# Softmax of a cross-attention kernel: one negation per head in place of one per four heads, transposes of the probabilities by pairs of heads

### Which function is being tuned?

```python
q = (layernorm(x) @ Wq + bq)            # 16 heads of 128
k = ctx @ Wk + bk;  v = ctx @ Wv + bv   # 4 heads of 128, each used by 4 query heads
q, k = rmsnorm(q, qn_w), rmsnorm(k, kn_w)
scores = einsum('bhsd,bhed->bhse', q, k) / sqrt(128) + mask
probs = softmax(scores, axis=-1)
x = x + einsum('bhse,bhed->bhsd', probs, v) @ Wo
x = x + moe_ffn(layernorm(x))           # top-1 of 8 experts, and a shared expert
```

### What does the change do?

ScalarE waits for a negation before each exponential; VectorE negates each maximum by itself, that of head h - 1 behind the masking of head h, and the last one behind it alone; TensorE transposes tiles 0 and 1 for heads 0 and 1 and then for heads 2 and 3, with a wait for the normalization ahead of each pair, and announces each tile with its last head.

```diff
@@ ScalarE
                 if attend:
-                    act.wait_ge(negated, s + 1)
                     for h in range(G):
+                        act.wait_ge(negated, 4 * s + h + 1)
                         nc.scalar.activation(probs[:, h, :], probs[:, h, :], ACT.Exp, bias=neg_top[:, h:h + 1],
                                              accum_out=total[:, h:h + 1]).then_inc(exped, 1)
@@ VectorE
                         nc.vector.tensor_tensor_reduce(probs[:, h, :], score_ps[h % 2][0:S, 0:SE], mask_sb[:], 1.0, LOWEST,
                                                        ALU.add, ALU.max, top[:, h:h + 1]).then_inc(masked, 1)
+                    if attend and h > 0:
+                        negate(s, h - 1)
                 if attend:
-                    dve.wait_ge(masked, 4 * s + 4)
-                    nc.vector.tensor_scalar(neg_top, top, -1.0, None, ALU.mult).then_inc(negated, 1)
+                    negate(s, G - 1)
...
+            def negate(s, h):
+                dve.wait_ge(masked, 4 * s + h + 1)
+                nc.vector.tensor_scalar(neg_top[:, h:h + 1], top[:, h:h + 1], -1.0, None, ALU.mult).then_inc(negated, 1)
@@ TensorE
             def turn_p(s, g, tiles):
 
-                for t in tiles:
-                    wait(pe, pT_lo, 3 * s + t - 1)
-                    for h in range(G):
-                        last = nc.tensor.transpose(pT_ps[(3 * g + t) % 2][0:TK, h * S:(h + 1) * S],
-                                                   probs[:, h, t * TK:(t + 1) * TK], ident[0:S, 0:S])
-                    last.then_inc(p_turned, 1)
+                for heads in (range(G // 2), range(G // 2, G)):
+                    pe.wait_ge(p_normed, 4 * s + heads.stop)
+                    for t in tiles:
+                        if 0 in heads:
+                            wait(pe, pT_lo, 3 * s + t - 1)
+                        for h in heads:
+                            last = nc.tensor.transpose(pT_ps[(3 * g + t) % 2][0:TK, h * S:(h + 1) * S],
+                                                       probs[:, h, t * TK:(t + 1) * TK], ident[0:S, 0:S])
+                        if G - 1 in heads:
+                            last.then_inc(p_turned, 1)
...
                 if attend:
-                    pe.wait_ge(p_normed, 4 * s + 4)
                     turn_p(s, g, range(KT - 1))
```

### What did one profiled run look like?

How to read it: one execution, slowest core, us unless ns; L and a number is a source line. 1 busy time by engine, 2 the same in 40 slices (tenths; PEclk the granted TensorE clock), 3 DMA queues, 4 the chain that set the end, 5 groups by cost and what they waited for, 6 DMA issues and landing times.

```text
span 1472.7 us, 21603 instructions
## 1 busy us (share of the span) xinstructions
PE 1370.1 (93%) x6927; PEld 1143.2 (78%) x6927; DVE 1007.1 (68%) x2496; ACT 823.1 (56%) x2312; POOL 233.3 (16%) x251
## 2 busy tenths in 40 slices
PE   4899999999999999999999978999968997999990
PEld 3688888888888888888888856888857885777770
DVE  4687777777777778777777765333353335999993
ACT  4466666666666666666666653222132114999981
POOL 1122222222122221222222210000001111110003
PEclk9999999999999999999999988999978998999996
DMA  7006101110110110111010054544562224662146
GB/s 255 28 26 184 47 26 41 46 47 15 45 47 26 41 41 26 41 47 46 26 34 26 20 162 120 154 128 128 174 238 79 86 86 153 206 207 94 51 143 214
DMA packets 113649, 132.74 MB, mean 90 GB/s; under 512 B 38437, under 2 KB 77973, under 8 KB 112914
## 3 DMA queue, kind: packets, MB, share of 16 engines
q1 hardware_dynamic: 104050, 102.01, 22.3%
q0 software_dynamic: 6320, 23.07, 4.9%
q10 hardware_dynamic: 3168, 6.29, 1.2%
HBM read 90.98 MB, written 40.37 MB: 89 GB/s over the span
## 4 chain that ended last, share of the span: by engine, by line
PE 87%; DVE 4%; DMA 3%; ACT 2%; POOL 1%; issue 1%; ACTq 1%; SPq 1%; DVEq 0%; POOLq 0%
PE score_ps L277 11%; PE score_ps L279 10%; PE score_ps L278 10%; PE pT_ps L1250 6%; PE k_ps L277 6%; PE k_ps L279 6%; PE k_ps L278 6%; PE o_ps L277 4%; PE o_ps L279 4%; PE o_ps L278 4%; PE qv_ps L277 4%; PE qv_ps L278 4%; PE qv_ps L279 4%; PE turn_ps L1348 2%; PE turn_ps L1329 1%
## 5 line engine op out<-in xcount | busy, mean ns | idle before, releaser
L1055 ACT ACTIVATE probs<-probs,small 112x375 f32<-112x375 f32 x256 | 152.9, 600 | 77.3 <-DVE small L1153 77.3
L1149 DVE CUSTOM_DVE_ANT_0 probs<-score_ps,mask_sb 112x375 f32<-112x375 f32 x256 | 134.1, 545 | 72.7 <-PE score_ps L279 72.7
L371 DVE TENSOR_TENSOR chunk_lo<-expert_sb,chunk_hi 128x512 fp32r<-128x512 f32 x252 | 160.2, 685 | 13.3 <-ACT chunk_hi L366 13.2
L994 POOL TENSOR_TENSOR small<-small,minus_half 112x4 f32<-112x4 f32 x64 | 76.1, 1189 | 539.5 <-DVE small L1163 539.5
L366 ACT CAST chunk_hi<-expert_sb 128x512 fp32r x252 | 149.1, 621 | 22.2 <-issue 10.6
L1087 ACT CAST pT_hi<-pT_ps 125x448 fp32r<-125x448 f32 x192 | 96.6, 539 | 97.0 <-PE pT_ps L1250 97.0
L1218 DVE TENSOR_TENSOR pT_lo<-pT_ps,pT_hi 125x448 fp32r<-125x448 f32 x192 | 113.0, 616 | 13.6 <-ACT pT_hi L1087 13.3
L1250 PE MATMUL pT_ps<-ident,probs 112*125 112x112 f32 x768 | 109.1, 279 | 5.8 <-DVE probs L1178 3.8
L1250 PEld LDWEIGHTS pT_ps<-ident,probs 112*125 112x125 f32 x768 | 100.0, 191 | 17.5 <-DVE probs L1178 4.8
L277 PE MATMUL qv_ps<-wq_hi,xT_hi 128*112 128x512 f32 x256 | 107.0, 418 | 0.0
L278 PE MATMUL qv_ps<-wq_lo,xT_hi 128*112 128x512 f32 x256 | 102.3, 400 | 0.0
(11 more groups left out here) (193 smaller groups left out, 3520.3 us busy)
## 6 DMA issues: line engine op xcount, KB each, us to landing
attended<-o_sb SPq DMA_DIRECT2D x64, 224.0 KB, 2.4
at_raw<-attended SPq DMA_DIRECT2D x14, 1024.0 KB, 6.0
ctx_raw<-ctxT SPq DMA_DIRECT2D x16, 750.0 KB, 4.6
xs_rows<-zeros SPq DMA_DIRECT2D x1, 5376.0 KB, 22.5
block_in<-xs_rows SPq DMA_DIRECT2D x21, 256.0 KB, 3.1
y_rows<-y_out SPq DMA_DIRECT2D x21, 256.0 KB, 2.2
expert_sb<-expert_gate POOLq DMA_DIRECT2D x5, 1024.0 KB, 6.0
expert_sb<-expert_up POOLq DMA_DIRECT2D x5, 1024.0 KB, 5.8
```

The lines of the kernel that those rows point to most:

```text
L371: nc.vector.tensor_tensor(chunk_part[k % RING][1][:], chunk_of(held, k), chunk_part[k % RING][0][:].bitcast(F32), ALU.subtract).then_inc(c ...
L994: nc.gpsimd.tensor_tensor(q_rs, q_ms, minus_half[0:S, :], ALU.pow).then_inc(q_rsqrt, 1)
L1055: nc.scalar.activation(probs[:, h, :], probs[:, h, :], ACT.Exp, bias=neg_top[:, h:h + 1], accum_out=total[:, h:h + 1]).then_inc(exped, 1)
L1149: nc.vector.tensor_tensor_reduce(probs[:, h, :], score_ps[h % 2][0:S, 0:SE], mask_sb[:], 1.0, LOWEST, ALU.add, ALU.max, top[:, h:h + 1]).t ...
```

### What were the times without the change?

| | before |
|---|---|
| time, median of 3 runs | 1478.13 us (1478.01 to 1478.4) |
| profiled execution: its own time | 1474.43 us |
| its span | 1472.7 us |
| TensorE (PE) busy | 1370.1 us (93%) |
| VectorE (DVE) busy | 1007.1 us (68%) |
| ScalarE (ACT) busy | 823.1 us (56%) |
| L1055 exponential, x256 | 152.9 us busy, 600 ns each |
| L1250 transposes of probabilities, x768 | 109.1 us busy |
| idle of PE before L1250 from 60 to 895 us | 5.8 us (VectorE L1178 3.8, L1218 2.0) |
| idle of PE before L1348 (transposes of q) | 8.6 us in 4 waits, for VectorE L1128 |
| granted clock, 850 to 860 us | 0.83 of full speed |

### Did it help?

The kernel now needs 0.66% less time.

| | before | after |
|---|---|---|
| time, median of 4 runs | 1478.07 us (1477.14 to 1478.4) | 1468.13 us (1465.34 to 1471.15) |
| ratio, 95% interval | | 0.9934 (0.9912 to 0.9956) |
| profiled execution: time, span | 1474.43, 1472.7 us | 1471.15, 1469.4 us |
| TensorE busy, from 300 to 600 us | 300.00 us, 1629 matmuls | 300.00 us, 1637 matmuls |

The kernel became 9.9 us faster. The profiled executions differ by only 3.3 us: that of before was 3.6 us faster than the median of its kernel, that of after 3.0 us slower than its own. A handy mark is VectorE's bias add of q (L1139), once per slot.

A forecast was written before the change was run, and what follows sets the result against it. TensorE was taken as the bound mid-attention, so only the last batch could pay: mechanics of 2.1 to 2.2 us plus about half a microsecond of clock, 2.7 us in sum. Forecast 1475.4 us, between 1471.8 and 1479.2.

The forecast's parts named there:

- an earlier exponential buys nothing there: Middle of the attention phase, 300 to 600 us: TensorE is busy throughout and is the bound, so no gain.
- the first scaling of q come 0.8 us earlier: Last batch, first slot: exponentials no longer bind, GpSimd's 1.01 us power does; scaled q ends near 847.6, 0.8 us earlier.
- the later mean that I had charged with 0.15 us: Last batch, first slot: the mean comes later, so GpSimd's power starts some 0.15 us later.
- the pairs hide the 0.24 us wait behind the transposes of q: Last batch, first slot: half of the eight transposes run before the last normalization, hiding TensorE's 0.24 us wait for probabilities.
- shorter waits give back half a microsecond of clock: TensorE after the last batch's waits, mean clock 0.83 from 850 to 860 us: another half microsecond or so may return.
- the third and fourth slots of the last batch gain 0.2 and lose 0.15 us: Last batch, where a 2.28 us split of output weights lies on VectorE behind the negation: 0.2 us gained, 0.15 lost.
- The way to the slower side: 60 slots: 192 more negations and a late first tile delay splits, 0.1 us each; 6 us less the gain, 1481.4 us.

### Why was the prediction wrong: the saturated slots waited as well, and the clock was under-sized?

Measured is 1468.13 us against 1478.07, a gain of 9.9 us where 2.7 were predicted. The gain has two parts of known size. In the body of the attention phase, the slots before the last batch, TensorE lost time in 30 slots (those of the third and fourth key/value head, g = 2 or 3) because the last normalization of the probabilities came late; the change brought it forward and took 4.3 us out of the body (791.35 to 787.09 us). In the first two slots of the last batch the change took out 6.0 us (27.70 to 21.70 us): 2.0 us of waiting for the scaled q, 0.85 us of waiting behind that, and 3.1 us because TensorE's clock no longer fell to half behind the shorter wait.

With the change made in all batches but the last, the kernel took 1474.63 us, 3.3 us less than before. With the change made in the last batch alone it took 1474.67 us, also 3.3 us less: its two slots gave the 6.0 us, but 2.65 of them went in the body, where its one negation per four heads came 0.07 us later than in the kernel before. These are medians of 10 and 8 runs. Without the clock's share the second kernel would have gained next to nothing (6.0 - 3.1 - 2.65 = 0.25 us), so that share is not an accident of one execution.

Step by step:

- The prediction said that TensorE is busy for the whole of 300 to 600 us, so an earlier exponential buys nothing there, and put no term for it into the sum. This step failed. That a busy TensorE is one that never ran dry, as the text under the table of before has it, does not hold here. Busy time was 300.00 of 300 us before and after, yet 1629 matmuls fitted before and 1637 after. In the 30 slots with g = 2 or 3, TensorE waited for the last normalization between the transposes of q and those of the probabilities; the modelled end of the first group covered the wait. It shows as distances of starts, from the transposes of q to those of the probabilities and from there to the next matmul: 0.47 and 0.89 us before, 0.38 and 0.81 after, so 0.17 us a slot, of which about 0.14 us reach the interval between slots. It also shows in the weight loads of TensorE, which stood still for 0.13 us ahead of the probabilities before and not at all after. In the kernel with the change in the last batch alone, the transposes of the body are those of before and the normalization ends 0.08 us later; its weight loads stand still for 0.21 us, and the body grew by 2.65 us. The Trainium skill says in Perfetto Trace Analysis, section Identifying the Most-Contended Engine, that matmul busy time is not a good measure of how close TensorE is to its peak, because its instructions are pipelined. The 8 extra matmuls in a stretch that was full agree.
- The prediction had the first scaling of q come 0.8 us earlier, and the wait of 2.25 us shrink by that. The mechanism was right: the exponentials stopped binding and the power on GpSimd took over (the -1/2 power of the mean square of q, 1.01 us). It came 1.0 us earlier (the wait is 1.24 us), because the later mean that I had charged with 0.15 us was not later at all: it starts 0.65 us behind the start of the fourth masking, against 0.67 before (845.19 - 844.52). The two negations behind the fourth masking take 0.27 us together where the old one took 0.17, but the first of them needs only the third maximum, which had long been there: they start 0.46 us behind the start of the fourth masking, where the old one started at 0.59 (845.11 - 844.52).
- The prediction had the pairs hide the 0.24 us wait behind the transposes of q. Right, and under-sized. From the transposes of q to those of the probabilities it was 0.85 us (848.41 to 849.26) and is 0.44. With the pairs alone each of the two slots gained 0.43 us, with the negation alone each took 0.43 us longer than with both.
- The prediction had shorter waits give back half a microsecond of clock. This term was the one most under-sized: it measured 3.1 us. Twelve matmuls of the projection took 4.40 us before (850.16 to 854.56) and 2.87 after (847.12 to 849.99): 1.5 us in each of the two slots. The mean clock of 0.83 over 10 us, which the prediction quotes, already says that some 1.7 us of full speed were missing behind the first wait alone (an estimate, 0.17 x 10). In the kernel before and in the four others whose last batch has one negation per four heads, TensorE is idle for 2.3 us ahead of the transposes of q in these slots, and in all ten slots the clock then went to half speed. In the three kernels with a negation per head in the last batch it is idle for 1.24 us, and in all six slots it stayed at full speed, also where the 0.24 us wait behind was left. The two levels are 1.2 and 2.4 GHz: 512 columns start 0.43 and 0.23 us apart. The Trainium skill, TensorE: Matmul & The Clock Gate, section Part 1, says that the throttled clock is the default and activity releases it; this trace agrees, as the clock rose again while the matmuls of the same projection ran without a wait (850.16 to 854.33).
- The prediction had the third and fourth slots of the last batch gain 0.2 and lose 0.15 us. On VectorE neither shows: behind the start of the fourth masking the scaling of q in the third slot began at 3.93 us where it had been 3.95, and in the fourth slot the last normalization ended at 4.64 us where it had been 4.65. The 2.28 us split of output weights stands ahead of the normalization in both kernels, so earlier exponentials buy nothing there. What TensorE gained stays open: the granted clock behind the second slot differs between the profiled executions for reasons outside these slots (see the last section).
- The way to the slower side was that 192 more negations and a first tile announced only after six transposes delay the next splits, for 0.1 us in each of 60 slots. At most 0.01 us a slot was seen: with the negation alone the body took 786.56 us, with both parts 787.09, 0.53 us more. That this is the late announcement was not shown. The pairs earn 0.85 us in the last batch, and the two kernels are equal in time (0.9941 and 0.9934 of the kernel before, with intervals of 0.0033 and 0.0044).

So the negation per head is the part that carries the gain: alone it took 1468.29 us, while the pairs alone, with the old negation, took 1471.85.

### What carries over to other kernels?

A TensorE that is busy 100% by its rows may still wait. Compare the distances of starts between groups with those in slots where the operand was surely early, and the count of matmuls in a full stretch, and look for gaps between the rows of the weight loads; 0.17 us in 30 of 64 slots, 0.14 of it net, made 4.3 of the 9.9 us. Where a wait on TensorE is followed by matmuls at half clock, price the shortened wait with the clock that comes back: here 1.0 us less waiting in a slot brought 1.5 us more through the clock. And two cures for one wait do not add up (in the body the negation per head alone gave 4.8 us, the pairs alone 4.1, both 4.3): try each alone, since one of them may also have a cost.

### What did the runs show of the hardware that was not expected?

The clock also decides how much of a gain an execution shows. From the 64th bias add of q to the first normalized row of the next phase (L635, h_out) 45.2 us passed in the profiled executions of the kernel before and of the one in which only ScalarE waits four times for the one negation, and 47.3 to 47.8 us in the other six, also in the one with the change in all batches but the last (47.6). So neither the change's slots nor its operations are the reason. Over 40 us of that work, before and then after, the rows differ in the granted clock:

```profile
875.60:915.60 40.00, 30.88 (x128) 25.45 (x129) 24.02 (x42) 17.21 (x24) 2.28 (x8) 0.83 0.39 114
```

```profile
868.00:908.00 40.00, 32.20 (x117) 26.36 (x118) 23.29 (x43) 17.03 (x24) 2.02 (x8) 0.70 0.37 105
```

A clock of 0.70 in place of 0.83 lets 117 matmuls through where there were 128. Whether it is the time at which the phase is reached that decides this, and whether it holds beyond the profiled executions, stays open. This stretch takes the profiled execution of after 2.4 us longer. A later start of the first slot (52.26 in place of 49.58 us, ahead of anything the change touches) costs it 2.7 us more, and the phases behind L635, which the change does not touch either, took 560.7 in place of 558.9 us. So of 10.3 us that the body and the two slots gained, 3.3 us are left between the two spans. The timed medians, 9.9 us apart, do not show this loss.

The power on GpSimd (L994), 1.01 us elsewhere in the last batch, took 3.00 us in the third slot of the last batch, in both kernels, while VectorE ran a split of the output weights of 2.29 us. After:

```profile
865.40 2.29 DVE L319 TENSOR_TENSOR wq_lo<-wo_stage,wq_hi 128x2048 fp32r<-128x2048 f32 x1
...
865.58 3.00 POOL L994 TENSOR_TENSOR small<-small,minus_half 112x4 f32<-112x4 f32 x1 [9.85 <-DVE small L1164]
```

The power ends at 868.58 us, 0.9 us behind the end of the split (867.69), and the scaling of q starts at 868.61. But the normalization of the first two heads, which waits behind the split on VectorE itself, ends only at 868.54. So the split alone would hold the scaling of q about as long; TensorE still waits 3.2 us for it in that slot, as before. That the split is what lengthened the power was not tested.
